# Layer 1's context attention: projections two batches ahead, scores at the head of TensorE's step

## The diff under test

The projections, which ran one batch ahead of the scores, run two batches ahead (f = n + 2), and a new index g = n + 1 names the batch whose queries and masked keys are finished. TensorE's step now begins with the scores of batch n; the projections of batch f follow, then the transpose of the scaled queries of g, the two output transposes of d, the transpose of x for batch n + 3, the transpose of the attended output, the key norm of f, the value sums of t and the output projection of d. ScalarE takes the first half of the exponentials first, then the key copy of f, the second half, and then the copy of the transposed queries of g. VectorE scales the queries of g at the head of its step and masks the keys of g after the division. The loop starts one step earlier, the value rows have four buffers for three and the inverse norms three for two.

```diff
--- before.py
+++ after.py
@@ -1043,7 +1043,7 @@
     def rows(self, K, Dh):
         self.Dh, self.cleared = Dh, self.core.nc.alloc_semaphore(f"{self.name}_cleared")
         self.sems.append(self.cleared)
-        self.V = [self.sb(f"V{k}", [K, 8, 4, 16]) for k in range(3)]
+        self.V = [self.sb(f"V{k}", [K, 8, 4, 16]) for k in range(4)]
         return self.V
 
     def clear(self, pool):
@@ -1053,7 +1053,7 @@
             pool.memset(v[:, :, 0:4:3, self.Dh:self.Dh + 1], 1.0).then_inc(self.cleared, 1)
 
     def wait_cleared(self, eng):
-        eng.wait_ge(self.cleared, 9)
+        eng.wait_ge(self.cleared, 12)
 
 
 def cosine_attention(core, name):
@@ -1082,7 +1082,7 @@
     xTs = s.lanes("xT", [D, T])
     qb, kb = s.lanes("qb", [T, D]), s.lanes("kb", [128, K])
     junk, ksq = s.sb("junk", [T, D]), s.sb("ksq", [128, K])
-    square, safe, rn = s.sb("square", [T, 1]), s.sb("safe", [T, 2]), s.lanes("rn", [T, 2])
+    square, safe, rn = s.sb("square", [T, 1]), s.sb("safe", [T, 2]), s.lanes("rn", [T, 2], n=3)
     qn, qTs = s.sb("qn", [T, D]), s.lanes("qT", [128, T])
     k4 = s.lanes("k4", [128, 4, K])
     PTs = s.lanes("PT", [K, 4, 4, T])
@@ -1128,7 +1128,7 @@
     def rows(j):
         return slice(j * 32, (j + 1) * 32)
 
-    first, last_step = -2, nb + 12
+    first, last_step = -3, nb + 12
 
     with stage_block(nc) as block:
         @block.sync
@@ -1141,7 +1141,7 @@
             given.wait(pool)
 
             def step(n):
-                f, i, u = n + 1, n - 6, n - 10
+                f, i, u = n + 2, n - 6, n - 10
                 if has(f):
 
                     at(pool, kb_ready, f)
@@ -1152,12 +1152,12 @@
                     pool.tensor_tensor(tile(kept, f), qb[f % 2][:], bor[:], ALU.add).then_inc(kept_ready, 1)
                     at(pool, q_safe, f)
                     at(pool, k_safe, f)
-                    if f >= 2:
-
-                        at(pool, P_ready[0], f - 2)
-                        at(pool, P_ready[1], f - 2)
-                        at(pool, qn_ready, f - 2)
-                    pool.tensor_tensor(rn[f % 2][:], safe[:], core.neghalf[:, 0:2], ALU.pow).then_inc(norm_ready, 1)
+                    if f >= 3:
+
+                        at(pool, P_ready[0], f - 3)
+                        at(pool, P_ready[1], f - 3)
+                        at(pool, qn_ready, f - 3)
+                    pool.tensor_tensor(rn[f % 3][:], safe[:], core.neghalf[:, 0:2], ALU.pow).then_inc(norm_ready, 1)
                 if has(i):
                     if i >= GL:
 
@@ -1184,9 +1184,12 @@
         @block.tensor
         def _(pe):
             def step(n):
-                f, t, d = n + 1, n - 1, n - 2
-
-                def score_products():
+                f, g, t, d = n + 2, n + 1, n - 1, n - 2
+                if f == 0:
+                    given.wait(pe)
+                if has(n):
+                    at(pe, q_ready, n)
+                    at(pe, k_ready, n)
                     if n >= 1:
 
                         at(pe, P_ready[0], n - 1)
@@ -1195,17 +1198,6 @@
                         for j in range(4):
                             last = pe.matmul(scores[:, j, c * T:(c + 1) * T], k4[n % 2][rows(j), c, :], qTs[n % 2][rows(j), :], start=True, stop=True)
                     last.then_inc(s_psum, 1)
-
-                def attended(a):
-                    for r in range(2):
-                        for j in range(4):
-                            last = pe.matmul(outT_ps[rows(j), a * T:(a + 1) * T], V[t % 3][:, 2 * j + a, 2 * r:2 * r + 2, :],
-                                             PTs[t % 2][:, j, 2 * a + r, :], start=r == 0, stop=r == 1, skip_group_check=True)
-                    if a == 1:
-                        last.then_inc(outT_psum, 1)
-
-                if f == 0:
-                    given.wait(pe)
                 if has(f):
 
                     at(pe, xT_ready, f)
@@ -1221,33 +1213,34 @@
                     pe.matmul(kT_ps, wk[:], key, start=True, stop=True).then_inc(k_psum, 1)
                     pe.matmul(q_ps, xTs[f % 2][:], wq[:], start=True, stop=True)
                     pe.matmul(v_ps, key, wv[:], start=True, stop=True).then_inc(qv_psum, 1)
-                if has(n):
-                    at(pe, q_ready, n)
-                    at(pe, k_ready, n)
-                    score_products()
+                if has(g):
+                    at(pe, qn_ready, g)
+                    if has(n + 2):
+                        at(pe, xT_ready, n + 2)
+                    pe.transpose(qT_ps, qn[:], core.ident[:]).then_inc(qT_psum, 1)
                 if has(d):
                     at(pe, outT_ready, d)
                     for a in range(2):
                         last = pe.transpose(ho_ps[:, a * T:(a + 1) * T], outT[:, a, :], core.ident[:])
                     last.then_inc(ho_psum, 1)
-                if has(n + 2):
-                    if n + 2 >= 1:
-                        at(pe, xT_ready, n + 1)
-                    if has(n):
-                        at(pe, q_ready, n)
-                    pe.transpose(xT_ps, tile(X, n + 2), core.ident[:]).then_inc(xT_psum, 1)
+                if has(n + 3):
+                    if n + 3 >= 1:
+                        at(pe, xT_ready, n + 2)
+                    if has(g):
+                        at(pe, q_ready, g)
+                    pe.transpose(xT_ps, tile(X, n + 3), core.ident[:]).then_inc(xT_psum, 1)
+                if has(d):
+
+                    at(pe, o_ready, d)
+                    if has(f):
+                        at(pe, kb_ready, f)
+                    pe.transpose(oT_ps, oSs[d % 2][:].rearrange("t h d -> t (h d)"), core.ident[:]).then_inc(oT_psum, 1)
                 if has(f):
 
                     at(pe, ksq_ready, f)
                     at(pe, qb_ready, f)
                     at(pe, v_ready, f)
                     pe.matmul(ssk_ps, ksq[:], core.ones[:, 0:1], start=True, stop=True).then_inc(ssk_psum, 1)
-                if has(d):
-
-                    at(pe, o_ready, d)
-                    if has(f):
-                        at(pe, kb_ready, f)
-                    pe.transpose(oT_ps, oSs[d % 2][:].rearrange("t h d -> t (h d)"), core.ident[:]).then_inc(oT_psum, 1)
                 if has(t):
                     at(pe, P_ready[0], t)
                     at(pe, P_ready[1], t)
@@ -1255,13 +1248,12 @@
                     if t >= 1:
 
                         at(pe, o_ready, t - 1)
-                    attended(0)
-                    attended(1)
-                if has(f):
-                    at(pe, qn_ready, f)
-                    if has(n + 2):
-                        at(pe, xT_ready, n + 2)
-                    pe.transpose(qT_ps, qn[:], core.ident[:]).then_inc(qT_psum, 1)
+                    for a in range(2):
+                        for r in range(2):
+                            for j in range(4):
+                                last = pe.matmul(outT_ps[rows(j), a * T:(a + 1) * T], V[t % 4][:, 2 * j + a, 2 * r:2 * r + 2, :],
+                                                 PTs[t % 2][:, j, 2 * a + r, :], start=r == 0, stop=r == 1, skip_group_check=True)
+                    last.then_inc(outT_psum, 1)
                 if has(d):
 
                     at(pe, oT_ready, d)
@@ -1276,7 +1268,7 @@
             given.wait(act)
 
             def step(n):
-                f, t, d, u = n + 1, n - 1, n - 2, n - 11
+                f, g, t, d, u = n + 2, n + 1, n - 1, n - 2, n - 11
 
                 def exponentials(half):
                     own = slice(2 * half, 2 * half + 2)
@@ -1287,8 +1279,10 @@
 
                         at(act, outT_psum, n - 2)
                     act.activation(PTs[n % 2][:, own], scores[:, own, :].rearrange("k j (c t) -> k j c t", t=T),
-                                   ACT.Exp, scale=rn[n % 2][0:K, 1:2]).then_inc(P_ready[half], 1)
-
+                                   ACT.Exp, scale=rn[n % 3][0:K, 1:2]).then_inc(P_ready[half], 1)
+
+                if has(n):
+                    exponentials(0)
                 if has(f):
                     at(act, k_psum, f)
                     if f >= 2:
@@ -1296,37 +1290,36 @@
                         at(act, ksq_ready, f - 2)
                         at(act, k_ready, f - 2)
                     act.activation(kb[f % 2][:], kT_ps, ACT.Identity, bias=bk[:, 0:1]).then_inc(kb_ready, 1)
+                if has(n):
+                    exponentials(1)
+                if has(g):
+                    at(act, qT_psum, g)
+                    if n >= 1:
+
+                        at(act, s_psum, n - 1)
+                    act.activation(qTs[g % 2][:], qT_ps, ACT.Copy).then_inc(q_ready, 1)
+                if has(f):
                     at(act, qb_ready, f)
                     if f >= 1:
                         at(act, q_safe, f - 1)
                     act.activation(junk[:], qb[f % 2][:], ACT.Square, accum_out=square[:]).then_inc(squared, 1)
-                if has(n):
-                    exponentials(0)
-                if has(n + 2):
```

(52 more changed lines are left out.)

## What the kernel has to compute

```python
def _L1_xattn_ref(query, key, value, Wq, bq, Wk, bk, Wv, bv, Wo, bo, ln_gamma, ln_beta):
    # query (32, 128, 128) is x, key and value (32, 120, 96) are both the context, 16 heads of 8
    Qp = query @ Wq + bq
    K = _l2norm(key @ Wk + bk)          # t / max(||t||, 1e-12) over all 128 columns
    V = value @ Wv + bv
    Q = _l2norm(Qp)
    # Q, K, V are split into 16 heads of 8
    scores = jnp.einsum('bhqd,bhkd->bhqk', Q, K) * 8 ** -0.5
    attn = jax.nn.softmax(scores, axis=-1)
    out = jnp.einsum('bhqk,bhkd->bhqd', attn, V)
    out = out.transpose(0, 2, 1, 3).reshape(B, Nq, 128)
    x = out @ Wo + bo + Qp
    return (x - mean(x)) / jnp.sqrt(var(x) + 1e-5) * ln_gamma + ln_beta

# the model: 4 layers, each with self-attention, context attention and a feed-forward part
...
x = _layernorm(x + _L1_xattn_ref(x, ctx_768, ctx_768, ...), axis=-1)
x = _layernorm(x + _L1_ffn_ref(x, ...), axis=-1)
...
```

## The kernel as it stood

| what | value |
|---|---|
| median of 3 runs | 1917.79 us (1896.98 to 1961.07) |
| the profiled execution's own time | 1900.12 us |
| its span, slowest core (core 1) | 1898.4 us |
| spans of the 8 cores | 1868.8 to 1898.4 us |
| PE busy over the span | 1347.2 us (71%) |
| PE busy from 1000 to 1230 us | 173.41 of 230.00 us, granted clock 0.83 |
| DVE, ACT, POOL busy in that stretch | 129.13, 134.35, 86.34 us |

### Its profile

How to read it: one execution, slowest core, us unless ns; L and a number is a source line. 1 busy time by engine, 2 the same in 40 slices (tenths; PEclk the granted TensorE clock), 3 DMA queues, 4 the chain that set the end, 5 groups by cost and what they waited for, 6 DMA issues and landing times. The chain is left out here.

```text
span 1898.4 us, 36907 instructions; the slowest of 8 cores (1868.8 to 1898.4 us)
## 1 busy us (share of the span) xinstructions
PE 1347.2 (71%) x12428; PEld 1064.2 (56%) x12428; DVE 1216.7 (64%) x4323; ACT 839.4 (44%) x2461; POOL 796.6 (42%) x1181
## 2 busy tenths in 40 slices
PE   6989984677776744965546888557945766677768
PEld 5777763455554544942325666447933655456546
DVE  3668778999946945857993556666837554443532
ACT  3545554777743402632325566535701143323532
POOL 1789986777746514532322343426452000210200
PEclk9999995988777956987777888858966887778879
DMA  3000003320022011331003000032220011013000
GB/s 93 3 3 2 3 5 71 74 53 7 7 52 76 1 50 27 51 72 28 16 6 112 2 2 2 1 106 76 73 60 13 11 35 68 1 25 108 2 1 7
DMA packets 72427, 66.57 MB, mean 35 GB/s; under 512 B 15160, under 2 KB 65712, under 8 KB 71760
## 3 DMA queue, kind: packets, MB, share of 16 engines
q1 hardware_dynamic: 66640, 51.47, 9.9%
q0 software_dynamic: 5168, 11.87, 3.0%
q10 hardware_dynamic: 432, 0.86, 0.2%
HBM read 52.38 MB, written 11.80 MB: 34 GB/s over the span
## 5 line engine op out<-in xcount | busy, mean ns | idle before, releaser
L3742 DVE MATCH_REPLACE8 topk_W<-topk_m,topk_W 128x120 f32<-128x120 f32 x384 | 98.8, 273 | 0.0
L1766 DVE TENSOR_REDUCE L0self_mpad<-L0self_bank 128x8 f32<-128x1024 f32 x64 | 75.4, 1219 | 27.9 <-PE L0self_bank L1591 27.9
L1699 ACT ACTIVATE L0self_PT<-L0self_bank 128x1024 f32<-128x1024 f32 x64 | 65.5, 1024 | 42.6 <-PE L0self_bank L1606 42.6
L1289 ACT ACTIVATE L1x_PT<-L1x_bank,L1x_rn 120x1024 f32<-120x1024 f32 x64 | 71.3, 1114 | 21.0 <-PE L1x_bank L1196 21.0
L3736 DVE MAX8 topk_m<-topk_W 128x8 f32<-128x120 f32 x384 | 80.1, 275 | 0.0
L1606 PE MATMUL L0self_bank<-L0self_mT,L0self_sel 32*128 32x128 f32 x1024 | 76.1, 288 | 0.8 <-DVE L0self_mT L1781 0.4
L3606 PE MATMUL topk_bank<-topk_diag,topk_P 128*120 128x128 f32 x256 | 45.4, 333 | 37.8 <-issue 34.2
L1606 PEld LDWEIGHTS L0self_bank<-L0self_mT,L0self_sel 32*128 32x128 f32 x1024 | 63.7, 190 | 13.9 <-DVE L0self_mT L1781 6.8
L3606 PEld LDWEIGHTS topk_bank<-topk_diag,topk_P 128*120 128x120 f32 x256 | 38.6, 227 | 43.2 <-issue 43.1
L3562 POOL TENSOR_TENSOR topk_P<-topk_ex,topk_left 128x480 f32<-128x480 f32 x32 | 38.4, 1199 | 53.0 <-ACT topk_left L3664 53.0
L2484 POOL DMA_INDIRECT L0ffn_xb<-L0ffn_rows,L0ffn_source x39 | 40.1, 1028 | 46.1 <-DMA L0ffn_xb<-L0ffn_rows,L0ffn_source 19.4
(11 more groups left out here) (893 smaller groups left out, 4753.4 us busy)
## 6 DMA issues: line engine op xcount, KB each, us to landing
toeplitz<-s4d_kernel SPq DMA_DIRECT2D x8, 1024.0 KB, 7.8
L2experts_table<-in_L_experts SPq DMA_DIRECT2D x8, 514.5 KB, 7.0
L3experts_table<-in_L_experts SPq DMA_DIRECT2D x8, 514.5 KB, 9.1
L0ffn_W<-in_L_experts_w SPq DMA_DIRECT2D x1, 4096.0 KB
L1ffn_W<-in_L_experts_w SPq DMA_DIRECT2D x1, 4096.0 KB
L0ffn_finished<-L0ffn_z SPq DMA_DIRECT2D x9, 256.0 KB
L1ffn_finished<-L1ffn_z SPq DMA_DIRECT2D x9, 256.0 KB
L0ffn_rows<-X SPq DMA_DIRECT2D x1, 2048.0 KB, 8.6
```

Source lines behind the costliest of these rows:

```text
L1289: act.activation(PTs[n % 2][:, own], scores[:, own, :].rearrange("k j (c t) -> k j c t", t=T), ACT.Exp, scale=rn[n % 2][0:K, 1:2]).then_in ...
L1699: act.activation(PTs[n % 2][:, own], scores[:, own, :].rearrange("k j (c t) -> k j c t", t=T), ACT.Exp, scale=-scale).then_inc(P_ready[hal ...
L1766: dve.tensor_reduce(mpad[half][:, own, 0:4], scores[:, own, :].rearrange("t j (c k) -> t j c k", k=T), AX.X, ALU.max).then_inc(max_ready[h ...
L3742: dve.match_replace(W[n % 2][:, h, :], m8[n % 2][:, q, h, :], W[n % 2][:, h, :] if q else scores[:, h, :], TAKEN).then_inc(R.taken, 1)
```

## On the chip

New time over old: 1.0076, so slower.

| | before | after |
|---|---|---|
| median, 20 runs each | 1900.57 us | 1917.3 us |
| ratio after to before, 95% interval | | 1.0076 (1.0051 to 1.01) |
| profiled execution | 1900.12 us | 1918.36 us |
| scores of the stage, first to last start, mean of 8 cores | 191.6 us | 207.4 us |
| mean step (that divided by 31) | 6.18 us | 6.69 us |

The change makes the kernel 0.76% slower, about 14 us. The medians are over all runs, while the ratio leaves out the executions that fell into a slower state of the chip, so the medians' difference (16.7 us) is a little larger. The stage itself accounts for the loss: 207.4 - 191.6 = 15.8 us in the profiled executions. The extra step in front costs next to nothing: from the stage's first matmul to its first scores there are 7.8 us on average where there were 7.6.

The account below looks back on a forecast made before the run. The prediction took one loop of waits within a 6.16 us step as the bound; the new loop's terms gave 6.0 us, 5.85 after overlaps, saving 0.3 us times 31, 9 us: from 1907 to 1898 us, range 1875 to 1922 us.

Parts of the forecast that it names:

- The extra step in front: Ahead of the stage's first scores: holds work that used to stand there before, so it costs nothing.
- a loop from the key projection through norms and queries to the last addition: Waits within a step, through norm matmul, power, scaled queries, output projection; bounds the undisturbed step at 6.16 us.
- the new wait: TensorE's transpose of x for batch n + 3 waits for ScalarE's query copy, made behind both halves of the exponentials.
- the new loop: Scores through query copy 4.08 us, then TensorE's transposes, norm matmul, value sums, output projection: 6.0 us, expected as 5.85.
- the 0.15 us taken off for overlaps: Neighbouring records in the new loop overlap by about 0.1 us, so 6.0 us summed became 5.85 us expected.
- the gain of 0.3 us a step, times 31: Stage's steps between first and last scores: 5.85 us instead of 6.16, times 31 is 9 us.
- The rival: New wait longer than summed, denser TensorE at low clock more often: step 6.9 us, adds 16, 1923 us; no separate chance.

## Looking back

### Why the prediction was wrong

The prediction said 1898 us, 9 us less than the 1907 us that it took for the kernel before (20 runs of it put that at 1900.57 us). Measured was a kernel 0.76% slower (interval 0.51% to 1.0%), some 14 us. The direction was wrong, though 1917.3 us lies inside the range of 1875 to 1922; the range held by its width and not by the mechanism.

**Main cause.** The change gathers TensorE's idle time of a step into one wait of 1.55 us, and TensorE is then granted the half clock in a stretch of most steps. The mean clock in the stage fell from 0.936 to 0.819, and the mean step rose from 6.18 to 6.69 us, 15.8 us over 31 steps. What shows it: with four useless value projections a step put into that wait (1.55 to 0.7 us), and nothing else altered, the clock was 0.989 and the mean step 5.98 us, 22 us less for the stage, with more work. With two of them (wait 1.1 us) the clock was 0.974 and the mean step 5.87 us. Steps wholly at full clock mostly took 5.85 us in all three kernels, so the wait is what differs.

**Right: what bounded the stage before.** The prediction named a loop from the key projection through norms and queries to the last addition. After the change the key projection's wait for that addition is gone from the waits (it was 13.0 of 24.4 us in 130 us on one core).

**Right: the new wait and the length of the new loop.** The transpose of x shares a PSUM bank with the transposed queries, which ScalarE copies behind both exponentials. The prediction summed 5.85 us for the new loop, and steps at full clock take 5.85 us most often; the new wait is 1.56 us long. Part of that match is luck: the terms add up to 6.0 us, and the 0.15 us taken off for overlaps was loose. The extra step in front costs nothing, as the prediction said (0.2 us).

**The step that failed: the gain of 0.3 us a step, times 31, with the clock left as it was.** The prediction took 5.85 from 6.16 us, the length of one step read off the trace, and multiplied by 31. Two things are wrong in it. First, 6.16 us was one of the longer steps. Over steps 4 to 29 of all 8 cores, the steps wholly at full clock took 5.90 us on average before and 5.88 after: 0.02 us gained, not 0.3. (Most later ones took 6.00 us, but the first ones 5.63 to 5.77.) Second, and this is the loss, the sum has no term for the clock. The steps that touch the half clock took 6.98 us in both kernels, but they went from 68 to 173 of 208. 105 steps more at some 1.1 us each, over 8 cores, is 14 us.

**The rival was half right.** The prediction's way to the other side had two parts, a wait longer than summed and more half clock for a denser TensorE: 6.9 us a step where its core had 6.4, so 16 us more, and 1923 us. The size came true: 0.51 us a step, 15.8 us. The new loop wasn't longer than summed, and it isn't a denser TensorE that brings the half clock. TensorE was busy equally long (127.67 and 127.78 us of 160 on one core) and got fewer matmuls done (1888, before 2055), its waits came to 24.4 and 27.9 us of 130, and filling it further raised the clock. What differs is that the longest wait is 1.6 us and not 0.9. The prediction looked at idle time in sum and not at how it was spread.

**What the wait's length alone doesn't explain.** With four useless output projections at the end of the step the wait stayed whole, and the clock was 0.98; with two it was 0.92, with eight 0.90. A higher busy share doesn't settle it, since the busiest has the lowest clock of the three. The traces show what does. On each core the times at which the clock falls lie on one even grid (whole multiples of one spacing apart), to within 2 ns, in every kernel measured here, whatever the length of its steps. As changed, 110 of the 142 waits of over 1.4 us that lay between two times of the grid had a fall behind them, and none of the 34 that such a time cut in two. With four output projections the step (6.75 us) is such that the grid cuts 168 of 208 waits, and only 11 falls follow. Waits of 1.1 and 0.7 us had 1 and no fall behind them, wherever they lay (204 and 216 waits). So the loss takes both, a wait of this length and steps that leave it uncut: the grid cut 34 of 176 such waits as changed, 119 and 109 of 208 with two and eight output projections, and 168 of 208 with four. What brings the 36 falls that the kernel before has in the same stretch, behind shorter waits, stays open. The Trainium skill, in "TensorE: Matmul & The Clock Gate", part 1 on the HAM clock gate, says that the gate's monitor runs free of the kernel's own start. The traces agree: the falls keep to their grid while the steps drift against it.

**What the change was worth without that wait.** With ScalarE's query copy moved ahead of the second half of the exponentials, the wait fell to 0.5 us or less on average, the mean step to 5.27 us at clock 0.969, and the kernel took 0.9898 of the time before (0.9827 to 0.9968, from three runs). That gain mixes a shorter loop with the higher clock. So the two-batch front and the scores at the head are sound, and one copy's place in ScalarE's order, behind the second half of the exponentials (1.11 us) and not ahead of it, is the difference between a gain of 1% and a loss of 0.76%.

### What to carry to other kernels

When idle time can't be removed from TensorE, look at how it is spread as well as at its sum: several short waits of up to 0.9 us kept the clock at 0.94 here, one of 1.55 us took it to 0.82. Don't take a clock that stayed high behind such a wait as proof that the wait is harmless: with another length of the step the same wait went with 0.98 and with 0.90. Before reordering, ask of each small copy that releases a shared PSUM bank what stands ahead of it on its engine. And when a matmul's median duration rises while its minimum stays, read the granted clock of the stretch before looking for a wait.

### What the runs showed of the hardware that was not expected

- In most steps of the changed kernel the wait of 1.55 us is followed, 0.2 to 1.2 us after the work resumed, by some 3.3 us at the half level (granted 0.50), although TensorE was then busy without a break. The Trainium skill, in "TensorE: Matmul & The Clock Gate", section "HAM oscillation — how this bites in real kernels", describes a loop whose waits of about 3 to 5 us send the gate back to half rate each time. This trace agrees in kind, but differs in size: here a wait of 1.55 us was enough, though not each time (110 of 176).
- Useless matmuls in the wait made the stage faster: from 207.4 to 182.1 us with two a step, to 185.4 us with four.
- The clock falls only at times of one even grid on each core, the same in every kernel (491 of 491 falls after the change, to within 2 ns). A wait of over 1.4 us that such a time cut in two had no fall behind it in the changed kernel (34 waits) and with two or four projections at the step's end (119 and 168); with eight, 12 of 109 had one.
- So the same wait of 1.6 us went with clocks of 0.92, 0.98 and 0.90 when only the work at the step's other end grew. The clock isn't a function of the wait or of the busy share alone.
